# A two-layer mixture-of-experts kernel: first passage of the first mixture in groups of 3 and 5 chunks instead of 2 and 6

**Profile.** The page is one execution under the profiler, slowest core; times in us unless marked ns, Lnnn a source line. Parts: engine busy times, 40 slices in busy tenths (PEclk is TensorE's granted clock), DMA queues, the critical chain, the costliest instruction groups (busy, mean ns, idle before and its releaser), DMA issues.

```text
span 699.5 us, 13116 instructions
## 1 busy us (share of the span) xinstructions
PE 624.4 (89%) x3647; PEld 480.7 (69%) x3647; DVE 449.4 (64%) x1882; ACT 328.0 (47%) x1038; POOL 367.8 (53%) x377
## 2 busy tenths in 40 slices
PE   4656899999889999998899998999998897899996
PEld 3556889886767666988899633676655784466674
DVE  6833556886999898764445615577737982557774
ACT  2223448667766553355445104555525740455451
POOL 0467646254312162777446774377660466237676
PEclk9659899999999999999999899999999986999999
DMA  9764675315103114465874415333629311915420
GB/s 293 284 207 120 195 218 148 122 52 207 51 1 84 26 55 107 111 199 188 231 205 161 154 61 183 110 115 104 184 47 234 126 57 53 243 49 176 112 84 15
DMA packets 85879, 93.95 MB, mean 134 GB/s; under 512 B 12152, under 2 KB 65307, under 8 KB 85552
## 3 DMA queue, kind: packets, MB, share of 16 engines
q1 hardware_dynamic: 73648, 74.23, 36.7%
q0 software_dynamic: 10880, 15.07, 6.4%
q10 hardware_dynamic: 1280, 3.81, 1.7%
HBM read 64.18 MB, written 33.76 MB: 140 GB/s over the span
## 4 chain that ended last, share of the span: by engine, by line
PE 47%; POOL 18%; DVE 12%; issue 11%; DMA 8%; ACT 2%; SPq 1%; ACTq 0%; DVEq 0%; POOLq 0%
POOL xs L1606 11%; PE ps L901 10%; PE ps L894 9%; POOL y L1610 5%; PE ps L829 4%; PE ps L821 4%; PE ps L843 3%; PE ps L876 3%; PE ps L736 3%; DMA y<-yt,xi 3%; PE ps L778 2%; DMA X<-y 2%; PE ps L884 2%; PE ps L869 2%; PE ps L908 2%
## 5 line engine op out<-in xcount | busy, mean ns | idle before, releaser
L1606 POOL DMA_INDIRECT xs<-X,IDX x128 | 125.7, 982 | 119.4 <-issue 71.5
L1499 ACT ACTIVATE ht<-ps,CL 128x128 f32<-128x128 f32 x336 | 92.5, 382 | 91.9 <-PE ps L821 86.2
L1610 POOL DMA_INDIRECT y<-yt,xi x84 | 83.0, 988 | 66.1 <-DVE yt L1242 51.8
L821 PE MATMUL ps<-xt,w1s 128*128 128x128 f32 x672 | 88.9, 285 | 4.4 <-DVE xt L1236 3.5
L829 PE MATMUL ps<-W,ht 128*128 (+1 forms) x672 | 87.4, 282 | 2.6 <-ACT ht L1499 1.7
L821 PEld LDWEIGHTS ps<-xt,w1s 128*128 128x128 f32 x672 | 83.5, 200 | 6.7 <-DVE xt L1236 4.0
L829 PEld LDWEIGHTS ps<-W,ht 128*128 128x128 f32 x672 | 81.7, 195 | 7.1 <-issue 6.7
L921 PE MATMUL ps<-MT,KC 128*128 128x512 f32 x136 | 65.4, 633 | 1.4 <-DVE SE L1334 0.5
L1597 POOL TENSOR_TENSOR sma<-sma,MH 128x4 f32<-128x4 f32 (+1 forms) x24 | 30.9, 1293 | 45.3 <-DVE sma L951 35.7
L1556 ACT ACTIVATE hb<-ps 128x320 f32<-128x320 f32 x64 | 27.0, 430 | 50.5 <-PE ps L894 50.4
L1549 ACT ACTIVATE w1s<-x,SE 128x128 f32<-128x128 f32 (+1 forms) x66 | 27.5, 483 | 49.5 <-DVE SE L1345 49.3
(11 more groups left out here) (214 smaller groups left out, 1292.2 us busy)
## 6 DMA issues: line engine op xcount, KB each, us to landing
w1s<-in_w SPq DMA_DIRECT2D x84, 256.0 KB, 3.0
W<-in_w1x SPq DMA_DIRECT2D x17, 512.0 KB, 5.2
wx<-in_w1x SPq DMA_DIRECT2D x15, 512.0 KB, 4.0
X<-y SPq DMA_DIRECT2D x24, 256.0 KB, 4.6
xs<-ZX SPq DMA_DIRECT2D x32, 185.0 KB, 5.1
xi<-xs SPq DMA_DIRECT2D x84, 66.0 KB
x<-xs SPq DMA_DIRECT2D x22, 148.0 KB, 2.3
X<-in_x SPq DMA_DIRECT2D x8, 264.0 KB, 7.2
```

Source lines behind the costliest of these rows:

```text
L821: r = e.matmul(ps[TILE_BANKS[i % n]][:, c * P:(c + 1) * P], W1[i % NW1][:, c * P:(c + 1) * P], XTT[i % NX][:, :], start=True, stop=True)
L1499: r = e.activation(HT[i % NHT][:, c, :], ps[TILE_BANKS[i % len(TILE_BANKS)]][:, c * P:(c + 1) * P], ACT.Gelu, bias=CL[:, bass.ds(r0 * 4 + ...
L1606: return e.indirect_dma_start(dst, bass.IndirectOffsetOnAxis(ap=IDX[:, n:n + 1], axis=0), X[:, n, 0:w], None, bounds_check=hi, oob_is_err= ...
L1610: return e.indirect_dma_start(dst, bass.IndirectOffsetOnAxis(ap=ix, axis=0), src, None, bounds_check=hi_home, oob_is_err=False, engine_sem ...
```

**Timings so far.**

- median of 3 runs: 703.21 us (701.41 to 703.81)
- profiled execution: 701.15 us, its span 699.5 us
- TensorE busy (its matmuls): 624.4 us, 89% of the span
- VectorE, ScalarE, GpSimd busy: 449.4, 328.0 and 367.8 us
- mean granted clock of TensorE: 0.947
- TensorE busy, tenths, first eight fortieths of the span: 4 6 5 6 8 9 9 9
- TensorE busy from 165 to 200 us: 30.64 of 35 us
- chain of waits, first 110 us: 21.3% GpSimd sends, 11.0% copies home, 10.2% scores on TensorE

**Reference program.**

```python
x = x + 0.5 * _L0_ffn_ref(_layernorm(x), wr, br, w1, b1, w2, b2)     # first mixture, first passage
x = x + _L0_attn_ref(_layernorm(x), ...)                             # convolution, pooled attention, 512 wide MLP
x = x + 0.5 * _L0_ffn_ref(_layernorm(x), ...)                        # first mixture, second passage
x = x + 0.5 * _L1_ffn_ref(_layernorm(x), gate_w, w1, w2)             # second mixture, capacity 320 of 16 experts
x = x + _L1_attn_ref(_layernorm(x), ...)                             # recurrence
x = x + 0.5 * _L1_ffn_ref(_layernorm(x), gate_w, w1, w2)

def _L0_ffn_ref(x, wr, br, w1, b1, w2, b2):                          # 8 experts, top 1, no capacity
    scores = jnp.einsum('bsh,he->bse', x, wr) + br
    expert_id = jnp.argmax(scores, axis=-1)
    h = jax.nn.gelu(jnp.einsum('bsh,ehf->ebsf', x, w1) + b1, approximate=False)
    y = jnp.einsum('ebsf,efh->ebsh', h, w2) + b2
    return jnp.einsum('ebsh,bse->bsh', y, one_hot(expert_id, 8))
```

**Change tried.** The first passage's groups are chunks 0 to 2 and 3 to 7 where they were 0 to 1 and 2 to 7. The first group now opens 12 tiles (8 before), the second 29 (33 before), 41 in all as before. The number of input chunks that come already transposed (`TURNED`) goes from 2 to 3 with it, and the batches in which VectorE handles scores become 3, 3 and 2 chunks. The second passage keeps its groups of 3, 2 and 3. The step lists of all five engines are new throughout; their beginnings are shown.

```diff
-SPLIT = ((2, 6), (3, 2, 3))
+SPLIT = ((3, 5), (3, 2, 3))
...
-BATCH = [range(0, 2), range(2, 5), range(5, 8), range(8, 11), range(11, 13), range(13, 15), range(15, 16)]
+BATCH = [range(0, 3), range(3, 6), range(6, 8), range(8, 11), range(11, 13), range(13, 15), range(15, 16)]
...
     "pe": """
-cen.0 pscore.0 pscore.1 pturn.0 pturn.1 pturn.2 rrank.0 pturn.3 pturn.4 pturn.5 pscore.2 pscore.3 pscore.4 pscore.5 pscore.6 pscore.7 rrank.1 tturn.0
+cen.0 pscore.0 pscore.1 pscore.2 rrank.0 pturn.0 pturn.1 pturn.2 pscore.3 pscore.4 pturn.3 pscore.5 pscore.6 pturn.4 pscore.7 rrank.1 tturn.0 tturn.1
...
     "dve": """
-pstat.0 pstat.1 pstat.2 pinv.0 plog.0 oh.0 pstat.3 ra.0 pstat.4 pstat.5 rb.0 pnm.0 rsel.0 rte.0 pstat.6 pstat.7 pinv.1 rslot.0 pinv.2 plog.1 plog.2
+pstat.0 pstat.1 pstat.2 pinv.0 plog.0 oh.0 pnm.0 ra.0 rb.0 rsel.0 rte.0 pstat.3 pstat.4 pstat.5 pstat.6 pinv.1 rslot.0 pstat.7 plog.1 pinv.2 plog.2
...
     "pool": """
 send.0 send.1 send.2 send.3 send.4 send.5 send.6 send.7 send.8 send.9 send.10 send.11 send.12 send.13 send.14 send.15 send.16 send.17 send.18 send.19
-send.20 send.21 send.22 send.23 send.24 send.25 send.26 send.27 send.28 send.29 send.30 send.31 home.0 home.1 home.2 home.3 home.4 home.5 home.6
+home.0 send.20 send.21 send.22 send.23 send.24 send.25 send.26 send.27 send.28 send.29 send.30 send.31 home.1 home.2 home.3 home.4 home.5 home.6
```

More of the change, by code:

```diff
@@ L179 @@
[L179 to L186, removed]
@@ new lines @@
+tw.10 tw.11 tw.12 tload.12 tw.13 tload.13 tw.14 tload.14 tload.15 tw.15 tload.16 tw.16 tload.17 tload.18 tw.17 tload.19 tload.20 tw.18 tw.19 tload.21
+tload.22 tload.23 tload.24 tw.20 tload.25 tw.21 tw.22 tw.23 tw.24 tload.26 tw.25 tload.27 tload.28 tload.29 yload.0 yload.1 tw.26 tw.27 tload.30
+tload.31 tw.28 tw.29 tw.30 yload.2 tload.32 tload.33 tload.34 tw.31 tw.32 tw.33 tload.35 tload.36 tload.37 tw.34 tload.38 tload.39 tload.40 tw.35
+tw.36 tw.37 tw.38 tw.39 tw.40 yload.3 yload.4 yload.5 yload.6 yload.7 fill.0 fill.1 fill.2 fill.3 fill.4 tw.41 fill.5 tload.41 tload.42 tload.43
@@ new lines @@
+tload.44 tload.45 tload.46 tload.47 tload.48 tw.42 tw.43 tw.44 tw.45 tload.49 tload.50 tload.51 wload.0 wload.1 tw.46 tw.47 fill.6 tload.52 tw.48
+tw.49 tload.53 tload.54 tw.50 tw.51 tload.55 tw.52 tw.53 tload.56 tw.54 tw.55 tload.57 tload.58 tw.56 tload.59 tw.57 tw.58 tload.60 tw.59 tload.61
+tload.62 tw.60 tw.61 tw.62 tw.63 tload.63 tload.64 tw.64 tload.65 tw.65 tw.66 tload.66 tload.67 tload.68 tw.67 tw.68 tload.69 tload.70 tload.71
+tload.72 tw.69 tw.70 tw.71 tw.72 tload.73 tload.74 tload.75 tload.76 tload.77 tw.73 tload.78 tw.74 tw.75 tw.76 tw.77 tw.78 yload.8 yload.9 yload.10
@@ new lines @@
+tload.79 tload.80 yload.11 tw.79 tw.80 tw.81 tload.81 wload.2 tload.82 tw.82 tw.83 tload.83 yload.12 yload.13 yload.14 yload.15 wload.3 wload.4
+wload.5 eload.0 eload.1 eload.2 eload.3 eload.4 eload.5 wload.6 wload.7 eload.6 wload.8 eload.7 eload.8 wload.9 wload.10 wload.11 eload.9 eload.10
+eload.11 eload.12 wload.12 wload.13 wload.14 eload.13 eload.14 eload.15 fill.7 fill.8 wload.15 wload.16 wload.17 fill.9 wload.18 fill.10 yload.16
+yload.17 yload.18 yload.19 yload.20 yload.21 yload.22 wload.19 store.0 yload.23 wload.20 wload.21 wload.22 eload.16 eload.17 eload.18 eload.19
@@ new lines @@
+tup.7 tdown.6 tdown.7 cen.1 tturn.9 tup.8 tturn.10 tturn.11 tup.9 tup.10 tdown.8 tdown.9 tup.11 tdown.10 tdown.11 tturn.12 tup.12 tturn.13 tup.13
+tturn.14 tdown.12 tturn.15 tup.14 tturn.16 tdown.13 tup.15 tdown.14 tturn.17 tup.16 tturn.18 tup.17 tturn.19 tdown.15 tturn.20 tdown.16 tup.18 tup.19
+tdown.17 tdown.18 tturn.21 tdown.19 tturn.22 tup.20 tturn.23 tup.21 tup.22 tturn.24 tdown.20 tdown.21 tdown.22 tturn.25 tup.23 tturn.26 tup.24 tup.25
+tdown.23 tdown.24 tup.26 tturn.27 tdown.25 tturn.28 tup.27 tdown.26 tturn.29 tup.28 aturn1.0 aturn1.1 tturn.30 tup.29 tdown.27 aconv.0 tturn.31
@@ new lines @@
+tdown.28 tdown.29 aconv.1 tturn.32 tup.30 tturn.33 tup.31 aturn2.0 tup.32 tdown.30 tturn.34 tdown.31 aq.0 tdown.32 tturn.35 ak.0 aturn2.1 tup.33
+tup.34 aq.1 av.0 tdown.33 tturn.36 tup.35 ak.1 tup.36 tdown.34 tdown.35 tturn.37 aturn3.0 av.1 tturn.38 tup.37 tup.38 tturn.39 tdown.36 tdown.37
+tdown.38 tturn.40 tup.39 aturn3.1 tup.40 aturn4.0 tdown.39 tdown.40 aup.0 aup.1 aup.2 aup.3 adown.0 aturn4.1 aturn1.2 aup.4 aup.5 aup.6 aup.7 aconv.2
+aturn1.3 adown.1 aturn1.4 aconv.3 aturn2.2 pturn.5 aq.2 pturn.6 av.2 ak.2 aconv.4 aturn1.5 aturn3.2 aturn2.3 aconv.5 aq.3 aturn4.2 ak.3 av.3 aup.8
@@ new lines @@
+aturn1.6 aconv.6 aturn3.3 aturn2.4 aup.9 aup.10 aturn2.5 aup.11 aq.4 ak.4 av.4 aturn4.3 adown.2 aq.5 aturn1.7 ak.5 pturn.7 aconv.7 aturn2.6 aturn3.4
+av.5 aup.12 aup.13 aturn3.5 aq.6 aup.14 aup.15 pscore.8 pscore.9 pscore.10 ak.6 av.6 adown.3 aturn4.4 aturn4.5 aturn3.6 aup.16 aup.17 aup.18 rrank.2
+aup.19 aturn2.7 adown.4 aq.7 aup.20 aup.21 aup.22 aup.23 aturn4.6 ak.7 pturn.8 pturn.9 pscore.11 pscore.12 av.7 aup.24 aup.25 aup.26 aturn3.7 aup.27
+rrank.3 adown.5 adown.6 aturn4.7 pturn.10 pturn.11 aup.28 aup.29 aup.30 tturn.41 aup.31 tturn.42 tup.41 tturn.43 adown.7 pscore.13 pscore.14 tturn.44
@@ new lines @@
+tdown.64 tturn.67 tup.66 tturn.68 tdown.65 tup.67 tdown.66 tturn.69 tup.68 tdown.67 tturn.70 tup.69 tturn.71 tdown.68 tturn.72 tup.70 tup.71 tturn.73
+tdown.69 tdown.70 tdown.71 tturn.74 tup.72 tup.73 tup.74 tturn.75 tdown.72 tdown.73 tturn.76 tup.75 tup.76 tturn.77 tdown.74 tdown.75 pturn.13
+tturn.78 tup.77 tdown.76 pscore.16 tup.78 tdown.77 qrank.0 tturn.79 pturn.14 pturn.15 tturn.80 pscore.17 tdown.78 tup.79 tup.80 tturn.81 qrank.1
+pturn.16 pscore.18 pscore.19 tup.81 tdown.79 tdown.80 tdown.81 tturn.82 qrank.2 tturn.83 tup.82 tup.83 pturn.17 tdown.82 tdown.83 pscore.20 qrank.3
@@ new lines @@
+eup.19 eup.20 eup.21 eup.22 eup.23 eback.3 edown.4 edown.5 eturn.6 eback.4 eup.24 eup.25 eup.26 eup.27 eturn.7 eback.5 edown.6 eturn.8 eup.28 eup.29
+eup.30 eup.31 eup.32 eup.33 eback.6 eup.34 eup.35 edown.7 eturn.9 edown.8 eup.36 eback.7 eup.37 eturn.10 eup.38 eup.39 eup.40 eback.8 edown.9 eup.41
+eturn.11 eup.42 eup.43 eup.44 eback.9 eup.45 eup.46 eup.47 edown.10 eturn.12 edown.11 eback.10 eup.48 eup.49 eup.50 eup.51 eback.11 eturn.13 edown.12
+eturn.14 eup.52 eup.53 eup.54 eup.55 eback.12 eup.56 eup.57 eturn.15 edown.13 eup.58 eup.59 eup.60 eback.13 edown.14 eup.61 eup.62 eup.63 eback.14
@@ new lines @@
+warm.55 warm.56 warm.57 warm.58 warm.59 warm.60 warm.61 warm.62 warm.63 warm.64 warm.65 warm.66 warm.67 eturn.16 eup.64 eup.65 eturn.17 eup.66 eup.67
+eup.68 eup.69 edown.16 eup.70 eup.71 eback.16 eturn.18 edown.17 eup.72 eup.73 eturn.19 eback.17 eup.74 eturn.20 eup.75 eup.76 eup.77 edown.18 eup.78
+eup.79 eback.18 eturn.21 edown.19 eup.80 eup.81 eup.82 eback.19 eup.83 eup.84 eup.85 edown.20 eturn.22 eup.86 eback.20 eup.87 eup.88 eup.89 eup.90
+eup.91 eturn.23 edown.21 eup.92 eup.93 eup.94 eup.95 eback.21 eturn.24 edown.22 eup.96 eup.97 eback.22 eturn.25 edown.23 eup.98 eup.99 eup.100
@@ new lines @@
+tx.24 ty.20 txb.23 ty.21 tn.25 tn.26 tx.25 txb.24 tn.27 ty.22 tn.28 tn.29 tx.26 astat1.0 ty.23 astat1.1 tx.27 anorm1.0 ty.24 txb.25 ty.25 txb.26
+anorm1.1 tx.28 axb.0 axb.1 tn.30 ty.26 tn.31 tx.29 tx.30 txb.27 txb.28 tn.32 tn.33 axb.2 ty.27 txb.29 acb.0 ax1.0 ty.28 astat2.0 txb.30 tx.31 txb.31
+txb.32 ty.29 anorm2.0 acb.1 tx.32 ax1.1 astat2.1 tx.33 tn.34 tn.35 txb.33 anorm2.1 tn.36 tn.37 ty.30 txb.34 tx.34 ty.31 txb.35 apoolq.0 tn.38 ty.32
+apoolk.0 txb.36 tx.35 apoolq.1 tx.36 ty.33 amulv.0 apoolk.1 ty.34 tx.37 ty.35 tn.39 ax2.0 tx.38 astat3.0 tn.40 amulv.1 txb.37 txb.38 anorm3.0 tx.39
@@ new lines @@
+ty.36 ty.37 ty.38 txb.39 tx.40 ax2.1 txb.40 astat1.2 ty.39 ty.40 axb2.0 axb2.1 astat3.1 anorm3.1 anorm1.2 astat1.3 aout.0 astat1.4 astat1.5 anorm1.3
+acb.2 astat1.6 anorm1.4 pstat.8 ax1.2 astat2.2 anorm1.5 astat1.7 anorm1.6 anorm2.2 aout.1 pstat.9 acb.3 acb.4 acb.5 ax1.3 anorm1.7 astat2.3 apoolq.2
+apoolk.2 anorm2.3 amulv.2 ax1.4 ax2.2 astat3.2 axb.3 axb2.2 anorm3.2 astat2.4 ax1.5 apoolq.3 anorm2.4 astat2.5 apoolk.3 anorm2.5 acb.6 amulv.3 axb.4
+axb.5 ax2.3 ax1.6 astat3.3 astat2.6 anorm3.3 axb2.3 apoolq.4 anorm2.6 apoolk.4 acb.7 amulv.4 aout.2 apoolq.5 pstat.10 apoolk.5 ax1.7 ax2.4 amulv.5
@@ new lines @@
+astat2.7 ax2.5 peps.0 astat3.4 astat3.5 apoolq.6 plog.3 anorm3.4 axb2.4 anorm3.5 apoolk.6 axb2.5 anorm2.7 amulv.6 aout.3 oh.3 ax2.6 ra.2 astat3.6 rb.2
+rte.2 pnm.3 anorm3.6 rsel.2 aout.4 pstat.11 apoolq.7 pstat.12 rslot.2 peps.1 rnext.1 apoolk.7 plog.4 amulv.7 oh.4 ax2.7 ra.3 axb.6 astat3.7 rb.3 pnm.4
+anorm3.7 axb2.6 rsel.3 aout.5 aout.6 rte.3 tn.41 tn.42 pstat.13 pstat.14 tx.41 axb.7 peps.2 tx.42 tn.43 tn.44 axb2.7 txb.41 rslot.3 tx.43 rnext.2
+tn.45 aout.7 txb.42 txb.43 txb.44 tx.44 tn.46 pstat.15 tx.45 pnm.5 peps.3 tn.47 plog.5 ty.41 rslot.4 oh.5 tx.46 plog.6 pnm.6 oh.6 tn.48 ty.42 ra.4
@@ new lines @@
+ex.3 egate.1 eout.0 erelv.4 erelv.5 eout.1 ex.4 ey.2 egate.2 egate.3 erelv.6 eout.2 erelv.7 erelv.8 ex.5 estat.6 ey.3 erelv.9 erelv.10 erelv.11
```

(63 more changed lines are left out.)

139 lines of the change are left out of this document (30 added, 109 removed).

**Effect.** Faster: a run takes 0.92% less time than it did.

The changed kernel takes 696.36 us (median of 17 runs, 689.35 to 701.82), the kernel before 701.15 us beside it (17 runs). The ratio is 0.9908 (95% interval 0.9888 to 0.9928), 6.5 us less. A second set of runs of both on one chip gave 0.9913 (0.9883 to 0.9943), 6.1 us less. The single executions of the changed kernel differ by up to 12 us: its first three have a median of 692.50 us, beside 703.21 us for the first three of the kernel before, and the other fourteen bring that down to the figures above. The profiled execution, 690.49 us, is among the shortest: its span of 688.9 us overstates the gain.

A forecast was written before the change was run, and what follows sets the result against it. Where the change acts, TensorE was taken to starve until routing finishes, not to be the bound. About 4 us from the first passage, 1.5 us from the attention layer and zero later made 5.5 us less: 698.0 us, range 693.5 to 703.0 us.

The forecast's parts named there:

- main term: First passage: earlier start of the second group's tiles, 29 remaining at 79 us, gains about 4 us.
- The forecast total, 5.5 us less (698.0 us): Whole kernel: 5.5 us less, 698.0 us; chances 0.78 faster by over 0.3%, 0.13 within 0.3%, 0.09 slower.
- The first passage gains about 4 us: First passage on TensorE: 75.2 + 4 x 1.9 - 79, at 1.9 us a tile, is about 4 us gained.
- the end of the twelve tiles of the first group: First passage, TensorE: twelve tiles started at 46 us, the first three on a slow clock, last until about 79 us.
- The other 20 sends follow without the 5.14 us gap: GpSimd, second group's sends: follow without the 5.14 us idle time and end near 70 us; group ready at about 75 us.
- The first tile starts at about 46 us: TensorE, first routed tile: starts at 46 us, 8.7 us later, after 12 sends from about 26 to 41.2 us.
- The third chunk's early rows save about 1.5 us in the attention layer: Start of the attention layer: having the third chunk's rows home early fills about 1.5 us of the pause.
- Later stages: zero, give or take 2 us: Later stages of the kernel: only the order changes, worth zero, give or take 2 us.
- The other side, 12 tiles that drag to 84 us: First group's tiles, held by weight loads and slow clock, end at 84 us; later orders cost 2 us: 704.5 us.

The follow-up runs named there:

- the run whose sends began and ended about 5 us earlier: Changed kernel with ScalarE's copy of the centred router weights put ahead of the square root of the variances: 689.64 us, ratio 0.9809 to the kernel before.

**Why the prediction's main term failed and another was too small.**

**The cause, as measured.** The change saves 6.1 to 6.5 us (4.8 to 6.1 us between the medians of all executions), and most of it in the attention layer. With the new groups and orders up to the end of that layer alone, the kernel was 4.5 us faster (ratio 0.9935, interval 0.9899 to 0.9972); with only the orders behind it 1.7 us (0.9975, to 1.0002, so this part isn't clear of zero). The reason is that the third chunk's rows belong to the first group now: they are loaded at 113.2 us, while tiles still run, instead of at about 160 us. Before, VectorE stood idle for 5.00 us at that point. From the last tile of the first passage to the last attention chunk the kernel before took 128.6 us, the changed kernel 123.6 us in both its traces. Loading that chunk late again, with the few steps that hang on it put back, made that stretch 126.7 us and the ratio 0.9958 instead of 0.9913: 3.1 us by either measure, though the two intervals (0.9926 to 0.9990 and 0.9883 to 0.9943) overlap a little. Most of the other 1.9 us is the clock of TensorE: it fell to 0.50 for 3.4 us twice in that stretch before and once after, and one such fall cost 1.7 us where two traces of the same step order could be compared. By this estimate the new orders of the attention steps gave near nothing by themselves.

**The forecast total, 5.5 us less (698.0 us), right in direction.** Against 703.21 us the forecast was 0.7% less; measured were 0.9% over 17 executions. The changed kernel's first three executions, the metric of the forecast, gave 692.50 us, 10.7 us less and below the range of 693.5 to 703.0 us; the seventeen lie nearer. That closeness is luck: two terms were wrong by about 4 us in opposite directions, and a third by under 2. The sums are loose by a little: 5.5 us below 703.21 us is 697.7 us, and 7 us above that is 704.7 us, not 704.5 us.

**"The first passage gains about 4 us": wrong, it gained nothing.** The 41st tile starts its last step at 156.3 us before and at 157.1 and 156.4 us after. The step that failed is the end of the twelve tiles of the first group, forecast at 79 us. They started at 47.4 us instead of 46 and took 35.3 us instead of 33, so they ended at 82.7 us; with that in the forecast's own sum, 75.2 + 4 x 1.9 - 82.7, the gain is 0.1 us. TensorE was busy for 29.6 of these 35.3 us, at first slowly: up to 58 us eight of its products took 1.93 us, later 1.16 us or less. Which of its short waits made up the rest wasn't isolated. The pause of 6.33 us did vanish as forecast, and so did the fall of the clock beside it (0.67 from 70 to 80 us before, 1.00 after), but that paid just for the late start and the longer run of tiles: at 82.7 us both kernels had the same TensorE work ahead (597 and 600 matmuls).

**"The other 20 sends follow without the 5.14 us gap": wrong too, but it cost nothing here.** This took the second group's routing as ready by 41 us, as it was at 37 us before. But its scores, statistics and ranks run on TensorE and VectorE behind the first group's, and they moved along with these: first send at 27.1 us instead of 22.4, second group at 47.3 us instead of 37.7, with 5.02 us of idle GpSimd between. With the start 4.6 us earlier it was 5.03 us. So the sends ended at 75 us, not near 70. The thirteenth tile still didn't wait for them: its rows were asked for at 78.05 us and taken up at 81.95 us, and in the run whose sends began and ended about 5 us earlier it started only 2.5 us earlier, again without a wait.

**"The first tile starts at about 46 us": 47.4 us.** The number is near, its reason was missed. ScalarE's new list puts the square root of the variances ahead of the copy of the centred router weights, and the root waits for the statistics of three chunks and a table load of 1.28 us. The scores started at 13.24 us. With the copy first they started at 8.65 us, when their last load had landed, and the first send left at 22.47 us, beside 22.36 us in the kernel before. So scoring a third chunk cost the sends 0.1 us where the forecast had 3.6 us, and the place of the copy cost them 4.6 us: that the forecast start was only 1.4 us off is luck again. The 41st tile then came 3.1 to 3.7 us earlier, at 153.4 us against 156.3 us before, so without the late copy the first passage does gain 2.9 us. The whole kernel took 0.981 of the time before (0.9758 to 0.9860), or 0.987 by the median of all six executions; how much of that is the copy isn't settled. The Trainium skill, in "PSUM — Partial Sum Buffer", section "Engine vs sequencer instructions", says that the queues of ScalarE, VectorE and GpSimd are strictly first in, first out; this trace agrees, with a copy of 0.15 us held back until 13.04 us.

**"The third chunk's early rows save about 1.5 us in the attention layer": the right mechanism, mis-sized.** It measured 3.1 us. I sized it by TensorE's idle time alone, 4.4 us from 165 to 200 us, and took a third. TensorE's idle time from 160 to 200 us fell from 4.7 to 1.9 us, and rose to 4.5 us again with the chunk loaded late, so more than half of it hung on that chunk.

**"Later stages: zero, give or take 2 us": they gave 1.7 us**, within that margin and not clear of zero, and the two halves of the change, run apart, add up to the whole (0.65% and 0.25%).

**The other side, 12 tiles that drag to 84 us:** they ended at 82.7 us, so this condition nearly came about. The kernel was still faster, since the gain came from the attention layer and didn't depend on them.
